# Attention on one core: value products issued for four k tiles at a time instead of two

**Trace summary.** One profiled execution on the slowest core, in us unless ns is written; L12 is line 12 of the kernel. 1 busy time (PEld: TensorE's weight loads), 2 busy tenths in 40 slices (PEclk: granted clock), 3 DMA queues, 4 the chain that ended last, 5 costly groups with the idle time before them and its releaser, 6 DMA issues. The chain is left out here.

```text
span 3693.0 us, 54945 instructions
## 1 busy us (share of the span) xinstructions
PE 3572.8 (97%) x17964; PEld 2347.2 (64%) x17964; DVE 2233.6 (60%) x3725; ACT 1597.7 (43%) x2990; POOL 1631.6 (44%) x604
## 2 busy tenths in 40 slices
PE   6998999999999999999999989799999999999999
PEld 4777455554545545555455448688888888887787
DVE  5542877776777777777777548644444444443627
ACT  3210266665666656666666643222222222213544
POOL 1111388887988888888888830000000000000010
PEclk8999799999999999999999999899999999999999
DMA  6662211111011111110100025621111111113222
GB/s 225 197 188 90 76 36 31 33 28 39 22 30 37 29 35 25 33 30 25 41 22 19 10 93 178 195 73 29 28 37 32 29 28 29 28 41 115 83 70 83
DMA packets 177698, 228.37 MB, mean 62 GB/s; under 512 B 39680, under 2 KB 120832, under 8 KB 173632
## 3 DMA queue, kind: packets, MB, share of 16 engines
q1 hardware_dynamic: 156496, 154.69, 14.9%
q0 software_dynamic: 18672, 68.70, 5.8%
q10 hardware_dynamic: 2304, 2.10, 0.2%
HBM read 162.13 MB, written 62.78 MB: 61 GB/s over the span
## 5 line engine op out<-in xcount | busy, mean ns | idle before, releaser
L748 DVE TENSOR_REDUCE att_chunk_max<-att_scores 128x1 f32<-128x512 f32 x2048 | 1269.7, 683 | 435.7 <-PE att_scores L819 433.5
L729 ACT ACTIVATE att_exp<-att_scores_T 128x512 f32<-128x512 f32 x2048 | 1046.7, 603 | 597.5 <-PE att_scores_T L833 585.1
L685 POOL TENSOR_TENSOR att_exp_pair<-att_exp 128x2048 f32<-128x2048 f32 x256 | 1168.5, 4580 | 271.8 <-ACT att_exp L729 271.7
L819 PE MATMUL att_scores<-att_k_stack,att_q_stack 96*128 96x512 f32 x2048 | 874.2, 449 | 17.1 <-DMA att_q_stack<-q_scratch 13.3
L833 PE MATMUL att_scores_T<-att_q_stack,att_k_stack 98*128 98x512 f32 x2048 | 748.2, 403 | 9.4 <-issue 6.7
L819 PEld LDWEIGHTS att_scores<-att_k_stack,att_q_stack 96*128 96x128 f32 x2048 | 393.1, 192 | 419.3 <-DVE att_chunk_max L748 204.5
L844 PE MATMUL att_y_acc<-att_exp,att_v_head 128*32 128x512 f32 x4096 | 496.3, 602 | 0.0
L833 PEld LDWEIGHTS att_scores_T<-att_q_stack,att_k_stack 98*128 98x128 f32 x2048 | 387.0, 189 | 159.0 <-ACT att_exp L729 64.6
L1206 POOL DMA_DIRECT2D inter_scratch<-gu_inter x84 | 45.4, 540 | 883.1 <-DVE gu_inter L1149 883.1
L703 POOL TENSOR_TENSOR att_exp_pair<-att_exp_pair 128x2048 f32<-128x2048 f32 x64 | 293.7, 4589 | 2.6
L1260 ACT ACTIVATE gu_magnitude<-gu_value 128x512 f32<-128x512 f32 x88 | 55.9, 635 | 516.7 <-DVE gu_value L1291 516.7
(11 more groups left out here) (190 smaller groups left out, 4847.1 us busy)
## 6 DMA issues: line engine op xcount, KB each, us to landing
att_q_stack<-q_scratch SPq DMA_DIRECT2D x96, 256.0 KB, 5.0
shared_raw<-in_wd_t POOLq DMA_DIRECT2D x34, 256.0 KB, 3.0
qkv_x_tile<-in_x SPq DMA_DIRECT2D x16, 512.0 KB, 4.8
q_scratch<-qkv_qk_out_hi POOLq DMA_DIRECT2D x32, 256.0 KB, 3.2
q_scratch<-qkv_qk_out_lo POOLq DMA_DIRECT2D x32, 256.0 KB, 4.3
qkv_wqkv_raw<-in_wmod POOLq DMA_DIRECT2D x8, 1024.0 KB, 7.5
qkv_wmod<-in_wmod POOLq DMA_DIRECT2D x8, 1024.0 KB, 8.1
y_scratch<-att_y_out SPq DMA_DIRECT2D x32, 256.0 KB, 2.4
```

What stands on the lines that cost most here:

```text
L685: nc.gpsimd.tensor_tensor(ps[PAIR_SLOT[j]][:], pr[2 * j % NP][:], pr[(2 * j + 1) % NP][:], ALU.add).then_inc(pair_done, 1)
L729: nc.scalar.activation(pr[k % NP][:, h * NB:(h + 1) * NB], stp[bank(u, c, GH * k + h)][:], ACT.Exp, scale=INV_SQRT_DH).then_inc(exp_done, 1)
L748: nc.vector.reduce_max(cmax[c % 2][:, q:q + 1], turn_buffer(u, c, q)[:], AX.X).then_inc(sm_done, steps_done(u, q))
L819: nc.tensor.matmul(turn_buffer(u, c, q)[:], qs[c % 4][0:SR, h, qt * P:(qt + 1) * P], ks[c // QB % 2][0:SR, kc * NB:(kc + 1) * NB], start=T ...
```

**Starting point.**

- time, median of 3: 3699.42 us (3698.27 to 3699.61)
- profiled execution, its own time: 3694.73 us
- its span in the trace: 3693.0 us
- granted TensorE clock, mean: 0.979
- TensorE matmul busy: 3572.8 us (97%)
- VectorE busy: 2233.6 us (60%)
- ScalarE busy: 1597.7 us (43%)
- GpSimd busy: 1631.6 us (44%)

**Reference program.**

```python
q = (x @ Wq.T).reshape(b, t, h_kv, g, d).transpose(0, 2, 3, 1, 4)   # g = 4 query heads per key head
k = (x @ Wk.T).reshape(b, t, h_kv, d).transpose(0, 2, 1, 3)
v = (x @ Wv.T).reshape(b, t, h_kv, d).transpose(0, 2, 1, 3)
att = jnp.einsum('bhgqd,bhkd->bhgqk', q, k) / scale
att = jax.nn.softmax(att, axis=-1)
y = jnp.einsum('bhgqk,bhkd->bhgqd', att, v)
```

**Patch.** Values are issued in every fourth step, for the four k tiles before it. The six denominators of a unit move to steps that are multiples of four: two at step 12 of their own unit, one at step 0 and three at step 4 of the next. The number of matmuls of each kind stays as it was.

```diff
-    DEN_AHEAD = (10, 12, 14)
-    DEN_LATE = (0, 2, 4)
+    GROUP = 4
+    DEN_AHEAD = (12, 12)
+    DEN_LATE = (0, 4, 4, 4)
...
-                    if k % 2 == 0:
-                        for b in (2, 1):
+                    if k % GROUP == 0:
+                        for b in range(GROUP, 0, -1):
                             if k > 0:
                                 by_v(u, c, g, k - b)
                             elif not is_first(u):
                                 by_v(u - 1, (c - 1) % BODY, g, KT - b)
-                        if k in DEN_AHEAD:
-                            denominators(u, DEN_AHEAD.index(k))
-                        if k in DEN_LATE and not is_first(u):
-                            denominators(u - 1, len(DEN_AHEAD) + DEN_LATE.index(k))
+                        for i, at in enumerate(DEN_AHEAD):
+                            if at == k:
+                                denominators(u, i)
+                        for i, at in enumerate(DEN_LATE):
+                            if at == k and not is_first(u):
+                                denominators(u - 1, len(DEN_AHEAD) + i)
...
-            for b in (2, 1):
+            for b in range(GROUP, 0, -1):
                 by_v(NU - 1, (NU - 1) % BODY, HKV - 1, KT - b)
             for i in range(len(DEN_AHEAD), ND):
                 denominators(NU - 1, i)
```

**Effect.** New time over old: 1.0221, so slower.

The changed kernel takes 3781.61 us (median of 4, 3778.97 to 3783.72) against 3699.52 us: ratio 1.0221, 95% interval 1.0206 to 1.0235. It is 82 us slower. The profiled execution has a span of 3780.8 us where the one before had 3693.0 us.

The account below looks back on a forecast made before the run. VectorE's chunk maxima were taken to set the pace: a joined cycle of 12.76 us against 12.08 us, 0.68 us more, times four joins in 31 units gives 84 us, little given back; 3781 us predicted, range 3745 to 3810.

Parts of the forecast that it names:

- VectorE paces although TensorE is busy for 97% of the time: Between value groups, a chunk maximum takes VectorE 0.62 us, two matmuls take TensorE only 0.47 us, so TensorE waits for banks.
- The group of four value tiles takes 3.58 us: TensorE's joined group: four tiles at 0.87 us each plus about 0.10 us on leaving the mode, 3.58 us.
- The stretch of sixteen score turns between two groups takes 9.18 us: TensorE's joined stretch: 4.20 us for eight turns plus eight more at VectorE's 0.62 us, 9.18 us.
- the price of a maximum, 0.62 us: VectorE's time for one chunk maximum back to back, from eight in 4.98 us; charged for each of eight further turns.
- The plain cycle: Eight score turns and a two-tile group without denominators before the change: 4.20 + 1.84 = 6.04 us.
- Three maxima: Three score banks let VectorE run three maxima behind; those beside the second group no longer run there after joining.
- a plain join: Joining two cycles without denominators into one: 12.76 us instead of 12.08 us, 0.68 us more.
- Four equal joins a unit: Four joins in some 31 of 32 units, each costing 0.68 us, together 84 us.
- Nothing beyond the joins, and little of it given back: For the whole kernel, the joins' 84 us was the only loss counted, with little of it given back elsewhere.
- The denominators are free: Moved denominators keep their number, and GpSimd's later pairs still come ahead of their readers; no cost was counted.
- The other side, 3615 us if VectorE did not hold TensorE up: Without VectorE's hold, 32 matmuls take 7.5 us, the joined cycle about 11.4 us, some 3615 us; chance of faster 0.06.

**Why the prediction was right, and which of its steps were off.**

**The cause.** The changed kernel is 82 us slower because VectorE's chunk maxima set the pace between the value groups. Three score banks let VectorE work on while TensorE does a group: it works on for 1.42 us into a group of two tiles and for 1.41 us into a group of four, so half as many groups hide half as much of its work. With the chunk maxima cut to half their columns in both kernels, a steady unit took 52.19 us with the change and 52.37 us without; with full maxima it took 56.15 and 54.07 us. The loss of 2.08 us a unit hangs on VectorE's pace; over 31 units it is 64 of the 87 us by which the two traces differ.

**VectorE paces although TensorE is busy for 97% of the time: right.** With the halved maxima the kernel before fell from 3699 to 3637 us.

**The group of four value tiles takes 3.58 us: right**, 3.57 us measured.

**The stretch of sixteen score turns between two groups takes 9.18 us: too long.** It took 9.00 us, 4.80 us more than a stretch of eight. The term that was mis-sized is the price of a maximum, 0.62 us, read as eight in 4.98 us. The busy time of such a row runs to the end of the last operation, while the next operation starts before the one ahead of it ends: one takes 0.68 us in the mean, sixteen in a row 9.76 us, so that the other fifteen starts lie (9.76 - 0.69) / 15 = 0.60 us apart. The Trainium skill (Perfetto Trace Analysis, "Optimizing Scalar/DVE Operations") says that the write-acknowledgement half of the overhead in the profiled latency of such an operation overlaps with the next one. The trace agrees that they overlap, with 0.68 us for one and 0.60 us from start to start. The plain cycle was put a little too short besides, at 6.04 us where the trace has 6.06 us. Three maxima were said to be hidden beside a group; the 1.42 us hide a little over two at 0.60 us, but the forecast's sum does not use that count. So a plain join, put at 0.68 us, costs 0.45 us by the cycles, and 0.44 us by the run with three joins a unit.

**Four equal joins a unit: wrong.** With value groups of two kept at a unit's last step but one and at the first step of the next, and so three joins a unit, a steady unit was 55.40 us and the kernel took 3743.8 us; the join over the unit's end costs 0.75 us. There the small VectorE operations on the transposed maxima (0.27 and 0.28 us) lost the group beside which they ran and now stand between two maxima. That they are the reason for the extra 0.31 us is read from the trace and not tested alone.

**Nothing beyond the joins, and little of it given back: wrong.** Two turns of the loop, the jumps from its end back to its start, cost 14 us more, a term that the sum did not have: TensorE stood still for 10 us at each, 3.4 us before. With the loads of queries, keys and values moved away from the turn it stood still for 6.8 and 6.4 us. The Trainium skill (Runtime: NRT & Kernel Launch, "Instruction fetch mechanics") says that a taken branch whose target is not in the current window forces a DMA fetch of the target before execution goes on. The trace agrees as far as it goes: one round of instruction packets passes in each wait of the kernel before, two rounds in each wait of the changed kernel, and the second comes later beside the 1.8 MB of loads (5.9 us behind the first, 3.2 us without them). It does not show which engine's instructions they carry, and why the changed kernel has a second round stays open. Units just ahead of the turns and the last two cost 9 us more, with no cause shown.

**The total.** The forecast of 3781 us met 3781.6 us by luck, because these errors offset each other: 84 us were forecast for the joins, the steady units gave 64 us, and the turns and ends gave 23 us in the traces.

**The denominators are free: right.** Moved alone they changed the time by a factor of 1.0005 (0.9996 to 1.0015), though GpSimd then waited 122 us for them in 1300 us of the trace, as in the changed kernel.

**The other side, 3615 us if VectorE did not hold TensorE up: too much.** That sum put a joined cycle at 11.4 us, though its parts, 7.5 us for 32 matmuls and 3.58 us for the group, make 11.1 us, and it compared it with two plain cycles that VectorE paces. With halved maxima two plain cycles fell to 11.82 us and the joined cycle took 11.54 us: a plain join gained 0.28 us, not 0.7 us, since ScalarE's exponentials at 0.5 us each pace next. The changed kernel still took 3645.9 us against 3637.3 us without the change, as its turns and its last units stayed longer. The Trainium skill (TensorEngine Tiling (Array Packing), "Key Properties") says that a change of the tiling mode drains TensorE, by which fewer groups should gain. The trace agrees in direction, with those 0.28 us a join, though no run parts the drain from the restart of the other engines; at the full width of the maxima the gain is outweighed.

**What to carry to other kernels.**

Where one engine makes work in bursts and another consumes it steadily through a few buffers, a pause between bursts hides no more of the consumer's work than the buffers hold: here 1.4 us, whether the pause took 1.86 or 3.57 us. Fewer and longer pauses then leave the consumer idle longer (2.70 us against twice 0.97 us). Before joining pauses to save switches, compare the consumer's time that one pause hides with the switch and restart saved, and look at what else ran beside the pause that goes away. Take a pace from start to start in a long row of one operation, not from its busy time divided by the count. Look at a loop's turn by itself: its cost changed here by 7 us a turn though the loop's work did not.

**What was not expected of the hardware.**

TensorE's stall at the turn of a loop depends on what lies around it. It was 3.1 to 3.5 us in the four kernels with a value group in the last step but one before it. Without that group it was 9.9 and 10.1 us while 1.8 MB of loads ran, 8.0 and 8.3 us with halved maxima beside the same loads, and 6.8 and 6.4 us without the loads. In every short stall one round of instruction packets passed, in every longer one two.
